# Six expert jobs in eight places, tokens stationary in the second products, two plain first steps, and network B's first products for all tokens at once

## The chip, the cores and the metric

The kernel runs as one program on the 8 cores of one Trainium2 chip, each core on its own 8 of the 64 batches. The metric is the device time of the slowest core in microseconds; lower is better.

## The reference, cut to what matters

```python
# x (64, 64, 256); label (64,) in 0..4; wi (5,256,1024), wo (5,1024,256)
# swi (2,256,1024), swo (2,1024,256); g1 (768,256), g2 (256,3); all float32
dense = lambda x, a, b: relu(x @ a) @ b
s0, s1 = dense(x, swi[0], swo[0]), dense(x, swi[1], swo[1])
eo = relu(einsum('bsd,bdf->bsf', x, wi[label])) ; eo = einsum('bsf,bfd->bsd', eo, wo[label])
gate_in = concatenate([eo[:, 0], s0[:, 0], s1[:, 0]], -1)        # token 0 of each batch
w = softmax(relu(gate_in @ g1) @ g2)                             # three weights a batch
out = x + eo * w[:, 0] + s0 * w[:, 1] + s1 * w[:, 2]
```

A core has 512 tokens (8 batches of 64). Every token passes through two shared networks, A (`swi[0]`, `swo[0]`) and B (`swi[1]`, `swo[1]`), and through the one expert that its batch's label names.

## The kernel before, in words

**Layout.** Features lie on the partitions: `x_raw` is 128 x (2 chunks of 256 features) x 512 tokens. A first product makes 128 of the 1,024 hidden features for n tokens, from 2 chunks of weights; this is one *step*, into one of 4 PSUM banks `hid`. ScalarE takes it out with ReLU (`relu`, L581). A second product (`project_*`) of the step adds its 128 features to the outputs: weights stationary, hidden tokens moving, outputs with features on the partitions again.

**Plain and split.** A plain product is one float32 matmul, which the trace shows as two records of its moving columns. A split product (`hidden_split` L333, `project_split` L364) takes both factors as fp32r halves (hi = ScalarE's copy, L615 for weights, L588 for hidden; lo = VectorE's difference, L726 and L720) and makes three fp32r matmuls, hi·hi, hi·lo, lo·hi, each one record of its columns. So 128 columns cost 256 column passes plain and 384 split, but a stationary block that serves 256 or 512 columns costs 2 or 4 times as much plain as an equal block of 128.

**Network A** (L472 to L480). The first PLAIN = 4 of 8 steps are plain, in two halves of 256 tokens (`hidden_half`, L352), straight from `raw_A[0]` and `x_raw` as they land. Steps 4 to 7 are split over 512 tokens. `project_A` (L383) follows LAG_A = 6 steps behind: 2 output chunks x 3 matmuls of 512 columns a step.

**The experts.** VectorE counts the labels and picks 5 *jobs* (`TAKES` = 4, 2, 2, 1, 1 batches; L760 to L804) so that any labels fit in 10 places of 64 tokens; GpSimd gathers each job's `wi` and `wo` (1 MB each) by an indirect DMA (`gather`, L283) and, with ScalarE, copies the batches' tokens to the places (`xs_raw`, L299, L642). Jobs 0 and 1 (2 batches, 128 tokens) are plain in both products (L348, L379); the big job (256 tokens) is split in both (L339, L370); the pair of 1-batch jobs runs side by side in the two column halves of the array with the tokens stationary: `hidden_pair` (L412), transposes back (`turn_hidden`, L428), `project_pair` (L439), transposes of its outputs (`turn_pair`, L451).

**Network B** (L548 to L576). All split, in two halves of 256 tokens: 16 steps of 6 matmuls of 256 columns, then as many of second products. Between them stand the gate's small products: `gate_known`, `gate_fold`, `gate_first`, `gate_logits` (L514 to L545). The weights that ScalarE and VectorE split go through three pairs of buffers (`wi`, `wo`, `wiB`).

**The end.** VectorE (L895 to L924), GpSimd (L315 to L321) and ScalarE (L695) add the four terms. The last quarter needs two VectorE operations after the last matmul (L904, L909), then a 128 KB store by SyncE.

**Order.** Every engine's order is written out by hand. TensorE first makes WARMUP = 2 matmuls on ones (L469), before the first loads land. SyncE issues x's first chunk by halves, `swi[0]` in five pieces, `swo[0]` in two (L255 to L262), waits for the big job's gathers, then loads B's weights, and after the last gather the gate's; ScalarE's queue issues the table of labels and x's other chunk (L654 to L656).

## Time and profile before

| what | us |
|---|---|
| median of 3 runs (lowest, highest) | 107.11 (107.04, 107.22) |
| profiled execution: span, slowest core (core 1) | 105.3 |
| profiled execution: spans of the 8 cores | 93.2 to 105.3 |
| median less that span (start and end around it) | 1.8 |
| TensorE busy, 606 matmul records | 99.6 |
| VectorE / ScalarE / GpSimd busy | 42.4 / 42.8 / 18.9 |
| HBM read / written | 16.11 / 0.52 MB |

The profiled execution has no time of its own in the record beside its span, so the table sets the span against the median of the runs. Durations are microseconds, unless marked ns; "x6" counts records. A matmul's duration in the trace is longer than the distance to the next, since matmuls are pipelined; the pace is a stretch divided by its records. "Granted clock" is the share of 2.4 GHz that TensorE was given.

### The profile page before, as it was taken

The page shows a single profiled execution, that of the slowest core. Times are in us where ns is not written, and L with a number is a line of the kernel's source. Part 1 is how long each engine was busy: PE and PEld are TensorE (multiplying, and loading weights), DVE is VectorE, ACT ScalarE, POOL GpSimd, SP SyncE. Part 2 cuts the span into 40 slices and gives each one's busy share as a digit, 9 for nine tenths or more (in the row PEclk, how much of TensorE's full clock was granted, in tenths as well). Part 3 has the DMA queues.
Part 4 walks back from the last instruction along what each step waited for, and adds up shares of the span by engine and source line. Part 5 has one row for each costly group of instructions (what it writes and reads, how often), then busy time and mean ns, then how long its engine had stood idle before and what let it go on. Part 6 is the DMA issues. An engine that isn't in the chain of part 4 may idle for free.

```text
span 105.3 us, 1665 instructions; the slowest of 8 cores (93.2 to 105.3 us)
## 1 busy us (share of the span) xinstructions
PE 99.6 (95%) x606; PEld 86.0 (82%) x606; DVE 42.4 (40%) x95; ACT 42.8 (41%) x97; POOL 18.9 (18%) x23
## 2 busy tenths in 40 slices
PE   6958999999999999999999999999999999999980
PEld 3427878888888999999999644986797999999970
DVE  0683499941000217441372600029041410489741
ACT  1304787270023294752627122284276110269300
POOL 5027600473000000337000000000000000048500
PEclk9999988888888888888888888888888888888888
DMA  2899999998994199329899807000000000000032
GB/s 71 178 236 314 372 314 367 317 324 224 280 236 180 22 302 386 123 56 352 233 296 311 324 28 300 0 0 0 0 0 6 0 0 0 0 6 0 3 119 81
DMA packets 4600, 16.74 MB, mean 159 GB/s; under 512 B 880, under 2 KB 2288, under 8 KB 3056
## 3 DMA queue, kind: packets, MB, share of 16 engines
q0 software_dynamic: 1440, 10.49, 31.7%
q1 hardware_dynamic: 2448, 5.58, 16.8%
q10 hardware_dynamic: 704, 0.57, 1.7%
q8 instruction: 5, 0.08, 0.3%
q14 instruction: 3, 0.02, 0.1%
HBM read 16.11 MB, written 0.52 MB: 158 GB/s over the span
## 4 chain that ended last, share of the span: by engine, by line
PE 89%; DMA 6%; SPq 1%; DVE 1%; issue 0%
PE hid L339 25%; PE out_bank L370 21%; PE job_bank L370 10%; PE hid L348 8%; PE job_bank L379 8%; DMA raw<-swi_in 6%; PE hid L358 5%; PE hid L424 4%; PE job_bank L445 4%; PE hid L436 1%; PE job_bank L534 1%; SPq L250 1%; PE job_bank L518 1%; DVE last L904 0%; PE job_bank L543 0%; DVE acc L909 0%
## 5 line engine op out<-in xcount | busy, mean ns | idle before, releaser
L720 DVE SCALAR_TENSOR_TENSOR h_lo<-hid,h_hi 128x256 fp32r<-128x256 f32 (+1 forms) x32 | 15.3, 489 | 20.3 <-ACT h_hi L588 20.0
L588 ACT ACTIVATE h_hi<-hid 128x256 fp32r<-128x256 f32 (+1 forms) x32 | 13.9, 440 | 20.1 <-PE hid L339 17.0
L370 PE MATMUL out_bank<-h_hi,wo_hi 128*128 128x256 f32 (+1 forms) x40 | 14.7, 368 | 0.0
L370 PE MATMUL out_bank<-h_lo,wo_hi 128*128 128x256 f32 (+1 forms) x40 | 14.2, 356 | 0.0
L370 PE MATMUL out_bank<-h_hi,wo_lo 128*128 128x256 f32 (+1 forms) x40 | 14.2, 355 | 0.0
L726 DVE TENSOR_TENSOR wo_lo<-raw,wo_hi 128x1024 fp32r<-128x1024 f32 x6 | 7.3, 1222 | 13.5 <-ACT wo_hi L615 13.5
L379 PE MATMUL job_bank<-h_plain,raw 128*128 128x128 f32 x64 | 11.3, 307 | 0.0
L348 PE MATMUL hid<-xs_raw,raw 128*128 128x128 f32 x64 | 11.1, 307 | 0.0
L588 ACT ACTIVATE h_plain<-hid 128x128 f32<-128x128 f32 x16 | 4.5, 281 | 14.8 <-PE hid L348 14.8
L348 PEld LDWEIGHTS hid<-xs_raw,raw 128*128 128x128 f32 x64 | 10.2, 222 | 0.3
L286 POOL DMA_INDIRECT raw<-wi_in,row_of x5 | 5.7, 1137 | 26.6 <-PE job_bank L379 19.1
L339 PE MATMUL hid<-x_hi,wiB_hi 128*128 128x256 f32 x32 | 10.2, 320 | 0.0
L379 PEld LDWEIGHTS job_bank<-h_plain,raw 128*128 128x128 f32 x64 | 10.0, 223 | 0.0
L339 PE MATMUL hid<-x_hi,wiB_lo 128*128 128x256 f32 x32 | 9.7, 304 | 0.0
L339 PE MATMUL hid<-x_lo,wiB_hi 128*128 128x256 f32 x32 | 9.7, 304 | 0.0
L370 PEld LDWEIGHTS out_bank<-h_hi,wo_hi 128*128 128x128 f32 x40 | 8.8, 220 | 1.1 <-issue 0.5
L315 POOL TENSOR_TENSOR acc<-e_out,gate 128x512 f32<-128x512 f32 x1 | 1.8, 1789 | 43.3 <-DVE gate L883 43.3
L358 PEld LDWEIGHTS hid<-x_raw,raw 128*128 128x128 f32 x32 | 6.0, 193 | 4.1 <-DMA raw<-swi_in 3.1
L370 PEld LDWEIGHTS out_bank<-h_hi,wo_lo 128*128 128x128 f32 x40 | 8.8, 220 | 0.7
L370 PEld LDWEIGHTS out_bank<-h_lo,wo_hi 128*128 128x128 f32 x40 | 8.8, 220 | 0.6
L358 PE MATMUL hid<-x_raw,raw 128*128 128x256 f32 x32 | 7.6, 386 | 1.6 <-DMA raw<-swi_in 1.6
L370 PE MATMUL job_bank<-h_hi,wo_hi 128*128 128x256 f32 x24 | 7.6, 318 | 0.0
(112 smaller groups left out, 181.5 us busy)
## 6 DMA issues: line engine op xcount, KB each, us to landing
raw<-swo_in SPq DMA_DIRECT2D x2, 512.0 KB, 9.7
raw<-swi_in SPq DMA_DIRECT2D x1, 1024.0 KB, 6.5
raw<-swo_in SPq DMA_DIRECT2D x1, 1024.0 KB, 9.2
raw<-swi_in SPq DMA_DIRECT2D x3, 256.0 KB, 6.7
g_sb<-g_in SPq DMA_DIRECT2D x1, 768.0 KB, 4.4
x_raw<-x_in SPq DMA_DIRECT2D x2, 128.0 KB, 4.3
raw<-swi_in SPq DMA_DIRECT2D x2, 128.0 KB, 3.9
x_raw<-x_in ACTq DMA_DIRECT2D x2, 128.0 KB, 4.5
```

The costliest lines, as they stand in the source:

```text
L286: pool.indirect_dma_start(raw_job[n][i][:, :], None, w, bass.IndirectOffsetOnAxis(row_of[:, RUNS[n]:RUNS[n] + 1], 0)).then_inc(gathered[n] ...
L315: pool.tensor_tensor(by_token(acc, 1), by_token(e_out, 1), gate_of(0), ALU.mult).then_inc(pool_step, 1)
L339: mm = pe.matmul(hid[s % HIDS][:, 0:n], w[:, o:o + P], x[:, c, x0:x0 + n], start=(c == 0 and i == 0), stop=(c == DC - 1 and i == 2))
L348: mm = pe.matmul(hid[s % HIDS][:, 0:n], w[:, o:o + P], x[:, c, x0:x0 + n], start=(c == 0), stop=(c == DC - 1))
L358: mm = pe.matmul(hid[f][:, half * HTOK:(half + 1) * HTOK], raw_A[0][:, o:o + P], x_raw[:, c, half * HTOK:(half + 1) * HTOK], start=(half = ...
L370: mm = pe.matmul(to[m], w[:, o:o + P], h[:, f, 0:n], start=(f == 0 and i == 0 and not (m and shared_bank)), stop=(f == FC - 1 and i == 2), ...
L379: mm = pe.matmul(to[m], w[:, o:o + P], h_plain[:, f, 0:n], start=(f == 0 and m == 0), stop=(f == FC - 1), skip_group_check=True)
L424: mm = pe.matmul(to[i * S:(i + 1) * S], xs_raw[:, c, x0:x0 + S], w[:, half, c], start=(c == 0), stop=(c == DC - 1), skip_group_check=True)
L445: mm = pe.matmul(job_bank[1][i * S:(i + 1) * S, 0:D], h_plain[:, f, i * S:(i + 1) * S], raw_job[n][1][:, f * D:(f + 1) * D], start=(f == 0 ...
L588: act.activation(to[:, chunk_of(s), 0:n], hid[s % HIDS][:, 0:n], ACT.Relu).then_inc(h_hi_done, 1)
L720: dve.scalar_tensor_tensor(out=h_lo[:, f, 0:n], in0=hid[s % HIDS][:, 0:n], scalar=0.0, in1=h_hi[:, f, 0:n].bitcast(F32), op0=ALU.max, op1= ...
L726: dve.tensor_tensor(lo[:, a:b], src[:, a:b], hi[:, a:b].bitcast(F32), ALU.subtract).then_inc(w_lo_done, 1)
```

## The change: what it does

- **Jobs.** Six jobs, `TAKES` = 2, 2, 1, 1, 1, 1, in exactly 8 places. They form four units: twins (jobs 2, 3), duo (job 0), duo (job 1), twins (jobs 4, 5). Places name batches instead of batches naming places. ScalarE copies two places, GpSimd six.
- **Tokens stationary.** In every second product the hidden tokens (128) are stationary and `wo`'s 256 output columns move, so outputs have tokens on the partitions. A duo's first product stays plain (`hidden_duo`), its second product is split (`project_duo`). Twins work as the pair did, but their outputs need no transposes.
- **A.** PLAIN = 2: two plain steps over 512 tokens, by chunk of x; six split ones. `project_A` starts after step 4. x is loaded whole, by chunk, all of it on SyncE's queue; `swi[0]` is laid out in the host for it.
- **B.** First products over 512 tokens (8 steps of 6 matmuls of 512 columns); second products in four blocks of 128 tokens, one PSUM bank each.
- **Experts' outputs** go to HBM in the order of tokens by an indirect DMA for each unit (`e_rows`) and are loaded back; x is loaded a second time with tokens on the partitions (`xt_in`).
- **Gate.** Token 0's rows are transposed (`turn_gate_in`), one gate for each partition; the sum is `add_term`, one VectorE operation for a term, and one for each block after its last matmul.
- WARMUP = 1; the split weights go through three pairs of buffers (`home`).

The diff, cut to its core:

```diff
-TAKES = (4, 2, 2, 1, 1)
-RUNS = (1, 2, 0, 3, 4)
...
+TAKES = (2, 2, 1, 1, 1, 1)
 JOBS = len(TAKES)
...
-BIG = 2
-PAIR = (3, 4)
...
-SMALLTOK = 2 * S
-
-PLAIN = 4
-WIA_ENDS = (0, 1, 2, 4, 6, 8)
-PLAIN_PIECE = (0, 1, 2, 2)
+TWINS1, DUO1, DUO2, TWINS2 = range(4)
+UNIT_JOBS = ((2, 3), (0,), (1,), (4, 5))
+UNIT_PLACE = (4, 0, 2, 6)
+PT = 2 * S
+
+PLAIN = 2
...
-WARMUP = 2
...
+WARMUP = 1
...
+WIA_ENDS = (0, PLAIN * P, 2 * PLAIN * P, H, H + Q, WCOL)
...
+    xt_in = dram("xt_in", [P, BLOCKS, D])
+    e_rows = dram("e_rows", [TOK, D], kind="Internal")
...
+        raw_A, raw_B = (raw[0], raw[1]), (raw[3], raw[7])
+        raw_job = [(raw[6], raw[7]), (raw[8], raw[0]), (raw[2], raw[4]), (raw[3], raw[5]), (raw[1], raw[4]), (raw[2], raw[5])]
...
+        A_to = [out_bank[k // 2][:, k % 2 * D:(k % 2 + 1) * D] for k in range(BLOCKS)]
+        B_to = [o[:, 0:D] for o in (*out_bank, *job_bank)]
...
+            for c in range(DC):
+                sp.dma_start(x_raw[:, c, :], x_in[c]).then_inc(x_loaded[c], 16)
+                load_wiA(c)
+            load_wiA(2)
+            load_wiA(3)
+            load_wiA(4)
...
+            sp.wait_ge(gathered[1][1], 16)
+            sp.wait_ge(hid_full, T1_KEEP + 2)
+            sp.dma_start(raw_B[0][:, :], block_of(swi_in[1], 0, WCOL)).then_inc(wB_loaded[0], 16)
+            sp.wait_ge(gathered[4][1], 16)
+            sp.wait_ge(w_lo_done, DUO1_WO + 2)
+            sp.dma_start(raw_B[1][:, :], block_of(swo_in[1], 0, WCOL)).then_inc(wB_loaded[1], 16)
             sp.dma_start(g1_sb[:, :, :], g1_in.rearrange("p (j n) -> p j n", n=D)).then_inc(g_loaded, 16)
             sp.dma_start(g2_sb[:, :, :], g2_in.rearrange("p (m k) -> p m k", k=K3)).then_inc(g_loaded, 16)
-            for m in range(DC):
-                sp.wait_ge(out_done, 1 + m)
-                sp.dma_start(out[1, m], acc[:, m, HTOK:TOK]).then_inc(stored, 16)
-            sp.wait_ge(stored, 16 * (1 + DC))
-
+            sp.wait_ge(hid_full, T2_KEEP + 2)
+            sp.dma_start(x_tok, xt_in).then_inc(xt_loaded, 16)
+            for u in range(4):
+                sp.wait_ge(e_written[u], 16)
+            sp.dma_start(e_out[:, :, :], e_rows.rearrange("(k p) d -> p k d", p=P)).then_inc(e_loaded, 16)
+            for k in (2, 3):
+                sp.wait_ge(out_done, 1 + k)
+                sp.dma_start(out[k], acc[:, k, :]).then_inc(stored, 16)
...
+            for i in range(2):
+                for j in UNIT_JOBS[TWINS1]:
+                    gather(j, i)
+            gather(0, 0)
+            gather(0, 1)
+            gather(1, 0)
+            pool.wait_ge(x_loaded[0], 16)
+            pool.wait_ge(x_loaded[1], 16)
+            for place in (0, 1, 2, 3, 6, 7):
+                pool.tensor_copy(xs_raw[:, :, place * S:(place + 1) * S], by_batch(x_raw, batch_at(pool, place))).then_inc(xs_rest_done, 1)
+            pool.wait_ge(hid_full, PLAIN)
+            pool.wait_ge(w_lo_done, A_WI + 3)
+            gather(1, 1)
+            gather(4, 0)
+            pool.wait_ge(hid_full, T1_KEEP + 2)
+            gather(5, 0)
+            pool.wait_ge(unit_done, TWINS1 + 1)
+            gather(4, 1)
+            gather(5, 1)
+            pool.wait_ge(e_rows_named, 1)
+            for u in range(4):
+                pool.wait_ge(unit_copied, u + 1)
+                to = bass.IndirectOffsetOnAxis(row_to[:, UNIT_PLACE[u] // 2:UNIT_PLACE[u] // 2 + 1], 0)
+                pool.indirect_dma_start(e_rows, to, unit_out[u % 2][:, :], None).then_inc(e_written[u], 16)
...
+            def project_A(f):
+                pe.wait_ge(w_lo_done, A_WO + 1 + f // FOUR)
+                pe.wait_ge(h_lo_done, splits_to(f))
+                for k in range(BLOCKS):
+                    for i, (h, w) in enumerate(((h_hi, home[1][0]), (h_lo, home[1][0]), (h_hi, home[1][1]))):
+                        mm = pe.matmul(A_to[k], h[:, f, k * P:(k + 1) * P], w[:, f * D:(f + 1) * D],
+                                       start=(f == 0 and i == 0 and k % 2 == 0), stop=(f == FC - 1 and i == 2), skip_group_check=True)
+                mm.then_inc(a_used, 1)
...
+            def project_B(k, *steps):
...
+                    for i, (h, w) in enumerate(((h_hi, home[0][0]), (h_lo, home[0][0]), (h_hi, home[0][1]))):
+                        mm = pe.matmul(B_to[k], h[:, f, k * P:(k + 1) * P], w[:, f * D:(f + 1) * D],
+                                       start=(f == 0 and i == 0), stop=(f == FC - 1 and i == 2))
+                    if f == FC - 1:
+                        mm.then_inc(block_done, 1)
...
+            def hidden_duo(u, four):
...
+                for g in range(FOUR):
+                    for c in range(DC):
+                        o = ((four * FOUR + g) * DC + c) * P
+                        mm = pe.matmul(hid[q % HIDS][:, g * PT:(g + 1) * PT], raw_job[j][0][:, o:o + P], xs_raw[:, c, x0:x0 + PT],
+                                       start=(g == 0 and c == 0), stop=(c == DC - 1), skip_group_check=True)
...
+            def project_duo(u):
...
+                    for i, (h, w) in enumerate(((a, hi), (b, hi), (a, lo))):
+                        mm = pe.matmul(unit_bank(u)[:, 0:D], h[:, f, 0:PT], w[:, f * D:(f + 1) * D],
+                                       start=(f == 0 and i == 0), stop=(f == FC - 1 and i == 2))
...
+            for c in range(DC):
+                pe.wait_ge(x_loaded[c], 16)
+                pe.wait_ge(wiA_loaded[c], 16)
                 for f in range(PLAIN):
+                    o = wiA_col(f, c)
+                    mm = pe.matmul(hid[f][:, :], raw_A[0][:, o:o + P], x_raw[:, c, :], start=(c == 0), stop=(c == DC - 1),
+                                   skip_group_check=True)
+                    if c == DC - 1:
+                        mm.then_inc(hid_full, 1)
+            hidden_A(2)
+            hidden_A(3)
+            hidden_A(4)
+            project_A(0)
+            hidden_A(5)
+            hidden_A(6)
+            project_A(1)
+            hidden_A(7)
+            hidden_twins(TWINS1, 0)
+            project_A(2)
+            hidden_twins(TWINS1, 1)
+            project_A(3)
+            turn_hidden(TWINS1, 0)
+            project_A(4)
+            turn_hidden(TWINS1, 1)
+            project_A(5)
+            hidden_duo(DUO1, 0)
+            project_A(6)
+            project_A(7)
+            project_twins(TWINS1)
+            hidden_duo(DUO1, 1)
+            hidden_duo(DUO2, 0)
+            project_duo(DUO1)
+            hidden_duo(DUO2, 1)
+            hidden_twins(TWINS2, 0)
+            project_duo(DUO2)
+            hidden_twins(TWINS2, 1)
+            turn_hidden(TWINS2, 0)
+            hidden_B(0)
+            turn_hidden(TWINS2, 1)
+            hidden_B(1)
+            project_twins(TWINS2)
+            hidden_B(2)
+            hidden_B(3)
...
+            for f in range(LAG, FC):
+                hidden_B(f)
+                project_B(0, f - LAG)
+            project_B(0, 4, 5)
+            project_B(1, 0)
+            project_B(0, 6, 7)
+            project_B(1, 1, 2)
+            turn_gate_in()
+            project_B(1, 3, 4)
+            gate_products()
+            project_B(1, 5, 6)
+            gate_hidden()
+            project_B(1, 7)
+            gate_logits()
+            project_B(2, *range(FC))
+            project_B(3, *range(FC))
...
+            relu_A(0)
+            relu_A(1)
+            relu_A(2)
+            act.wait_ge(woA_loaded[0], 16)
+            upper(A_WO)
+            relu_A(3)
+            relu_A(4)
+            act.wait_ge(woA_loaded[1], 16)
+            upper(A_WO + 1)
...
+            for i in range(3):
+                lower(A_WI + i)
+            low_A(0)
+            low_A(1)
+            low_A(2)
             lower(A_WO)
...
+            def add_term(k, n, src, g, to):
+                return dve.scalar_tensor_tensor(out=acc[:, k:k + n, :], in0=src, scalar=gate[:, g:g + 1], in1=to[:, k:k + n, :],
+                                                op0=ALU.mult, op1=ALU.add)
+            dve.wait_ge(xt_loaded, 16)
+            dve.wait_ge(e_loaded, 16)
+            for k in (0, 2):
+                ordered(add_term(k, 2, e_out[:, k:k + 2, :], 0, x_tok))
+                ordered(add_term(k, 2, s_out[:, k:k + 2, :], 1, acc))
+            for k in range(BLOCKS):
+                dve.wait_ge(block_done, k + 1)
+                add_term(k, 1, B_to[k].rearrange("p (k d) -> p k d", k=1), 2, acc).then_inc(out_done, 1)
```

## Rows read from the trace of the kernel before

**Rows 1.** each core: span and mean granted TensorE clock

```profile
core 1: 105.3 us, clock 0.838
...
core 6: 93.2 us, clock 1.000
```

**Rows 2.** the page: the chain that ended last, shares by engine

```profile
PE 89%; DMA 6%; SPq 1%; DVE 1%; issue 0%
```

**Rows 3.** TensorE, first records: start, duration (us), line, shape, count

```profile
1.00 3.72 PE L469 MATMUL hid<-ones 128*128 128x512 f32 x4 [1.00 <-POOL ones L280]
4.55 1.03 PE L358 MATMUL hid<-x_raw,raw 128*128 128x256 f32 x4
```

**Rows 4.** chain that ended last, in order of time: start, duration (us), what

```profile
8.30 5.45 PE hid L358 x24
...
18.72 1.57 PE out_bank L370 x6
...
21.87 6.30 PE out_bank L370 x24
...
48.63 0.53 PE job_bank L379 x4
...
53.16 0.80 PE hid L339 x6
...
59.56 2.26 PE hid L424 x8
61.83 1.02 PE job_bank L370 x6
...
66.92 0.53 PE hid L436 x4
...
70.39 4.36 PE job_bank L445 x32
...
80.84 0.67 PE job_bank L518 x8
...
89.46 0.94 PE job_bank L534 x8
...
102.29 0.43 DVE last L904
102.75 0.42 DVE acc L909
```

**Rows 5.** SyncE's queue: start, duration (us) of its DMA issues

```profile
3.06 0.91 SPq L250 DMA_DIRECT2D raw<-swi_in x2
4.00 1.34 SPq L262 DMA_DIRECT2D raw<-swo_in x2
```

**Rows 6.** DMA issues between 3.9 and 4.4 us: KB, us to landing

```profile
raw<-swo_in SPq DMA_DIRECT2D x1, 512.0 KB, 8.5
raw<-swi_in SPq DMA_DIRECT2D x1, 256.0 KB, 7.3
```

**Rows 7.** ScalarE around the first second products

```profile
12.73 1.66 ACT L588 ACTIVATE h_hi<-hid 128x512 fp32r<-128x512 f32 x3
14.28 1.05 ACT L615 ACTIVATE wo_hi<-raw 128x1024 fp32r<-128x1024 f32 x1
```

**Rows 8.** VectorE there

```profile
15.95 1.22 DVE L726 TENSOR_TENSOR wo_lo<-raw,wo_hi 128x1024 fp32r<-128x1024 f32 x1
```

**Rows 9.** core 1, windows: us, TensorE busy, granted clock, DMA share, GB/s

```profile
14.00:15.00 1.00, 1.00 (x5) 0.84 1.04 315
```

**Rows 10.** the same view of core 7

```profile
9.00:10.00 1.00, 1.00 (x3) 0.50 1.07 328
...
12.00:13.00 1.00, 1.00 (x5) 0.82 1.03 279
```

**Rows 11.** the page: gathers of expert weights, median us to landing

```profile
raw<-wi_in,row_of POOLq DMA_INDIRECT x5, 9.4
raw<-wo_in,row_of POOLq DMA_INDIRECT x5, 10.9
```

More of the change, by code:

```diff
@@ L364, in project_split @@
-            def project_split(s, to, n, shared_bank, chunks=range(DC)):
-                f = chunk_of(s)
-                for m in chunks:
-                    o = f * D + m * P
-                    for i, (w, h) in enumerate(((wo_hi, h_hi), (wo_hi, h_lo), (wo_lo, h_hi))):
-                        mm = pe.matmul(to[m], w[:, o:o + P], h[:, f, 0:n],
-                                       start=(f == 0 and i == 0 and not (m and shared_bank)),
-                                       stop=(f == FC - 1 and i == 2), skip_group_check=True)
-                mm.then_inc(h_used, 1)
@@ new lines, in hidden_twins @@
+            def hidden_twins(u, half):
+                q = (T1_KEEP if u == TWINS1 else T2_KEEP) + half
+                hid_free(q)
+                if half == 0:
+                    if u == TWINS1:
+                        pe.wait_ge(xs_twins1_done, 2)
+                    else:
+                        pe.wait_ge(xs_rest_done, 6)
+                to = hid[q % HIDS][:, :].rearrange("p (g q) -> p g q", q=P)
+                for c in range(DC):
+                    for i, j in enumerate(UNIT_JOBS[u]):
@@ new lines, in gate_products @@
+            def gate_products():
+                pe.wait_ge(g_loaded, 48)
+                pe.wait_ge(unit_copied, TWINS2 + 1)
+                pe.wait_ge(hid_taken, G_IN + 1)
+                for j in range(K3 * DC):
+                    g = j % GROUPS
+                    mm = pe.matmul(gate_parts[g * GROUP:(g + 1) * GROUP, :], gate_in[:, j, :], g1_sb[:, j, :],
+                                   start=(j < GROUPS), stop=True, tile_position=(0, g * GROUP), skip_group_check=True)
+                mm.then_inc(parts_done, 1)
@@ L660, in _ @@
             for c in range(DC):
-                for half in range(HALVES):
-                    act.wait_ge(x_loaded[half][c], 16)
+                act.wait_ge(x_loaded[c], 16)
                 act.activation(x_hi[:, c], x_raw[:, c], ACT.Copy).then_inc(x_hi_done, 1)
-            slots = []
-            def look_up(first, end):
-                act.wait_ge(placed, 1)
-                slots.extend(columns(act, b) for b in range(first, end))
-            beside = {s: [] for s in range(STEPS)}
-            for k, s in ((A_WI, 0), (A_WI + 1, 0), (A_WO, 3), (A_WO + 1, 4)):
-                beside[s].append(lambda k=k: upper(k))
@@ L700, in _ @@
-            for s in range(STEPS):
-                n = s // FC - 1
-                if s < PAIR0_STEP or s >= B0:
-                    relu(s, TOK if s < FC else HTOK if s >= B0 else tokens(n)[1])
-                elif s < PAIR0_STEP + PAIRH:
-                    keep_pair(s - PAIR0_STEP)
-                else:
-                    relu_pair(s - PAIR0_STEP - PAIRH)
-                for fn in beside[s]:
-                    fn()
-            act.wait_ge(half_done, 1)
-            act.dma_start(out[0].rearrange("c p t -> p c t"), acc[:, :, 0:HTOK]).then_inc(stored, 16)
+            for i in range(3):
+                act.wait_ge(wiA_loaded[2 + i], 16)
+                upper(A_WI + i)
@@ new lines, in _ @@
+            relu_A(6)
+            relu_A(7)
+            keep_twins(TWINS1, 0)
+            keep_twins(TWINS1, 1)
+            relu_twins(TWINS1, 0)
+            relu_twins(TWINS1, 1)
+            relu_duo(DUO1, 0)
+            act.wait_ge(gathered[0][1], 16)
+            act.wait_ge(hid_full, FC)
+            upper(DUO1_WO)
+            upper(DUO1_WO + 1)
+            act.wait_ge(a_used, FC)
+            for i in range(DC):
+                a = act.activation(s_out[:, 2 * i:2 * i + 2, :], out_bank[i][:, :].rearrange("p (k d) -> p k d", d=D), ACT.Copy)
@@ new lines, in _ @@
+            relu_B(0)
+            relu_twins(TWINS2, 1)
+            relu_B(1)
+            act.wait_ge(wB_loaded[1], 16)
+            upper(B_WO)
+            upper(B_WO + 1)
+            copy_unit(TWINS2)
+            relu_B(2)
+            relu_B(3)
+            for s in range(4, FC):
+                relu_B(s)
+            take(G_IN, gate_in[:, :, :], hid[G_IN % HIDS][:, 0:K3 * DC * GROUP].rearrange("p (j t) -> p j t", t=GROUP), ACT.Copy)
+            take(G_HIDDEN, gate_h[:, :, :, :], hid[G_HIDDEN % HIDS][:, 0:DC * B].rearrange("p (m o b) -> p m o b", o=1, b=B)
+                 .to_broadcast([P, DC, P // B, B]))
```

818 lines of the change are left out of this document (308 added, 510 removed).

## The prediction

> **What bounds the kernel now.** I read the cores first. Core 1 takes 105.3 us at a mean clock of 0.838, core 6 takes 93.2 at 1.000 [rows 1]: the metric is set by cores whose clock is reduced, so TensorE's work must be priced at that clock. Then the chain of waits: TensorE holds 89% of it and DMA 6% [rows 2]. Then its pieces in order of time [rows 4]. From 8.30 us, when the third piece of A's first weights has come, to the last second product, TensorE's pieces follow each other with hardly a gap; behind them stand two VectorE operations of 0.43 and 0.42, and the store. So whatever takes records from TensorE counts in full, and what the other engines do counts only where TensorE would wait for it. The time is paid in moving columns: 6 records of 256 columns take 0.80 (133 ns each), 24 of 512 take 6.30 (262 ns each), and 4 float32 records of 128 columns take 0.53 (133 ns each, two records for each product) [rows 4]. Which operand is stationary does not show in these paces; the second products of the pair already move weights against stationary tokens.
>
> The profiled execution has only its span, 105.3; the median is 1.8 above it. I make the sum on the span and add the same 1.8.
>
> **The sum, from the first second product of A on.** I take that product as the mark, since before it the two kernels are bound by loads and after it by TensorE. It starts at 18.72 [rows 4].
>
> *Start of the mark.* Of A, the new kernel has done five first steps when it gets there, the old one seven. The chain to it is no longer TensorE's own, but loads, ScalarE and VectorE. The last piece of A's first weights was issued at about 3.5 and landed after 7.3, at 10.8; the first half of its second weights, issued at 4.0, after 8.5, at 12.5 [rows 5, 6]. The bytes ahead of both are the same in the new order (x 0.5 MB, weights 1.0 MB), so I keep the times; the gathers start some 0.6 us earlier, since the naming chain is three small VectorE operations shorter. ScalarE then takes that last piece (0.55, as one of the three 128x512 in rows 7) until 11.4, the first three steps (1.66) until 13.0, and the half of the second weights (1.05) until 14.0 [rows 7]; VectorE subtracts it in 1.22 [rows 8]. The mark comes at 15.3. TensorE would be ready sooner: the first split step needs 1.0 MB landed (about 8.9, since it was 0.9 MB at 8.30 in rows 4), one ScalarE and one VectorE operation, so it starts at 10.2; three split steps at full clock, 18 records at 0.227 (5.45 / 24, a float32 record of 256 columns costs what an fp32r one of 512 does), end at 14.3. So there is a new wait of about 1.0 on TensorE; everything else of the kernel stands behind it in TensorE's queue. Bounds: 14.3 (no such wait) and 16.9 (both second-weight loads delayed like a gather, 10.9 from issue in rows 11, instead of 8.5). I take 15.3: **-3.4**.
>
> *First steps left behind the mark.* Before, one step (6 records of 512), now three (18): 12 x 0.262 = **+3.15**.
>
> *A's second products and B's first.* A: 48 records of 512 (12.6) become 96 of 256 (12.8). B's first products go the other way, from 96 of 256 to 48 of 512. B's second products stay 96 of 256. **0.0**.
>
> *Experts.* Before: jobs 0 and 1 are 2 jobs x 2 products x 8 steps x 2 chunks x 2 records = 128 records of 133 ns, 17.1; the big job 96 records of 133, 12.8; the pair 2 x 2.26 + 2 x 0.53 + 4.36 = 9.9; its output's two transposes 0.3. Together 40.1. After: the duos' first products 64 records, 8.5; their split second products 2 x 8 x 3 = 48 records, 6.4 (plain they would be 64); the twins 2 x 9.9 = 19.9. Together 34.8: **-5.3**. This is the core of the change: the places go from 10 to 8, no expert token is split in its first product, but a second pair-shaped unit is paid, which costs 9.9 for 128 tokens where a duo costs 7.5.
>
> *Changes of shape.* After a piece of the pair the next 6 records take 1.02 instead of 0.80 [rows 4]. There are about three more such places: **+0.7**, between 0 and 1.2.
>
> *Gate.* Before 8 + 4 + 8 + 4 records, now 6 transposes and 12 + 4 + 4 records. At 0.67 for 8 wide and 0.94 for 8 small ones [rows 4] both come to about 2.6: **0.0**. Its handoffs have second products of block 1 between them (0.4 to 0.8 each), and ScalarE's broadcast copy before the logits may show by 0.3; the high bound is 1.
>
> *Tail.* One VectorE operation behind the last matmul instead of two (0.43 and 0.42 in rows 4), the store still 128 KB: **-0.45**.
>
> Sum: -3.4 + 3.15 - 5.3 + 0.7 - 0.45 = -5.3. Span 100.0, median 107.11 - 5.3 = **101.8**.
>
> **What I cost at nothing, and its cover.** By adding the records up, the new TensorE timeline is: twins' first half at 23.3, duo 1 at 35.3, twins' second products until 45.0, second twins at 54.6, B's first step at 62.9, B's second products from 75.7, the gate's transposes at 85, end near 97.4.
> - *Gathers*: twelve of 1 MB instead of ten. Six more issues (about 1 us each) stand ahead of GpSimd's copies, which end near 23; the first copies are wanted at 35. Rows 9 show 315 GB/s while the DMA engines are full, 3.3 us a MB. Until the second twins start, 12.6 MB must have come (x, A, ten gathers), 40 us from about 5 on: 45 against 54.6. The last two second weights wait for the twins' end at 45 and land 9.4 to 10.9 later [rows 11], for 66.6; B's second weights are queued on SyncE behind the fifth job's, at 56, wanted split at 75.7. If this cover were gone, TensorE would wait by the difference.
> - *The experts' outputs* go to HBM and back: second twins done at 70.9, copy and issue until 72.5, a write and a 512 KB load that, priced like gathers at worst, take 9.4 each and end at 91; at best the write is like the last store (landed 2.1 after the VectorE operation before it, 103.2 to 105.3 [rows 4]) and the load about 3, and end at 78. Little else is moving then, so I take 80 against 85.
> - *VectorE at the end*: four 128x512 terms and the gate need about 4.5 us and have 48 records, 6.4 us, beside them; the last block waits for none.
> - *ScalarE and VectorE* take a 512-column step in 0.55 and 0.7 where TensorE needs 1.58.
>
> **Rivals.**
> 1. *The clock starts low.* After WARMUP = 2 the first plain records run at the upper level (4 in 1.03 us at 4.55), while the warm-up's own records, four in 3.72 us, are at the lower one, 1.2 GHz [rows 3]. Halved, the warm-up ends near 2.8 and TensorE idles until about 5. Core 7, after sparse work, shows a granted clock of 0.50 at 9 us and only after 12 us the way back to 1.00, although TensorE was busy all through both of these windows [rows 10]. If the plain steps run at 1.2 GHz, they are 8 records of 0.9 and last from 5.0 to 12.2; three split steps bring the mark to 16.1 at best, 17.4 if the first is slow too: +0.8 to +2.1, so 102.6 to 103.9. If only the first four plain records run low (5.0 to 8.6), the first split step starts at 10.5, and the wait ahead of the mark hides it all: that case is in my forecast. The Trainium skill, "TensorE: Matmul & The Clock Gate", under "What's actually happening", has the low clock as the default that activity releases; by that rule, which speaks against a shorter warm-up, the sum would be 102.6 or above, and rows 3 and 10 agree with it in kind. Chance 0.17.
> 2. *Slower than before: supply.* TensorE waits for the second twins' gathers at 54.6. From a lateness of 5.3 us the kernel is slower than before; that is 12.6 MB by 59.9, a pace under 230 GB/s where rows 9 show 315. At 200 GB/s they come at 68, 13 late: 115. For it: 2 MB more are moved in the same time and all 8 cores draw on the memory at once. Against it: the trace shows the full pace on such a stretch. Chance 0.06.
> 3. *The way through HBM is late.* Landing at 91 instead of 80 stops TensorE for 6 at the gate's transposes, 107.8; at 86 to 88 it costs 1 to 3, 103 to 105. Chance 0.07.
> 4. *The front wait is not there or the clock falls later.* The mark at 14.3 gives 100.8. The fall to about 0.81 came between 14 and 15 us [rows 9]; each microsecond that it comes later gives 0.19. A chip whose cores all stay like core 6 would give some 12 less. The Trainium skill, same page, under "Seeing it yourself", describes a limiter that takes a whole die down under dense matmuls; here cores of the same profile stood at 0.838 and 1.000. Chance 0.10, nearly all of it near 100.5.
>
> The forecast itself has 0.60, from 100.9 to 102.6; all that is left is slower or faster within those bounds.
>
> **How the numbers follow.** Likeliest 101.8. Downwards the range takes in rival 4 and the absent shape changes, 99.9; upwards all of rival 1 and the mild half of rival 3, 104.2. That leaves out rival 2 and the bad end of 3. Faster by over 0.2% (about what a measurement of this kernel can tell from none): the forecast, rivals 1 and 4, most of 3, together 0.91; within it 0.02; slower 0.07.
>
> **What would show it.** The first second product of A at 15 to 16 with TensorE idle about 1 us before it, and VectorE's subtraction of A's second weights named as releaser. Plain records of 512 columns at 0.43 or at 0.85 apart tell rival 1. 48 and 64 records of 133 ns for the duos. No wait of TensorE on a gather, and the transposes of the gate without idle time. One VectorE operation after the last matmul. I am wrong if TensorE's idle time after 16 us exceeds 2, or if records of 256 columns with tokens stationary are not 133 ns apart.

## The result, and the profile after

The changed kernel takes 93.2 us (median of 4 runs, 92.84 to 102.83); the kernel before took 107.16 beside it (4 runs, 107.04 to 107.29). The ratio is 0.8689, with a 95% interval from 0.8639 to 0.8738. The forecast was 101.8 with a range down to 99.9: the sign was right, the size was not, and the time lies outside the range.

One thing is needed to read the numbers. Cores 0 and 1, 2 and 3, 4 and 5, 6 and 7 share their clock's fate: in an execution such a pair either keeps a mean granted clock near 1.00 or falls to about 0.83. I call the latter a *fallen pair* and an execution without one *clear*. The 102.83 above had cores 2 to 5 at 0.838 to 0.841, with spans of 100.1 to 100.7, and the others at 1.00 with 90.5 to 91.0; the other three were clear.

The cores of the profiled execution after, to be set against [rows 1]:

```profile
core 1: 90.9 us, clock 0.991
core 2: 91.1 us, clock 1.000
...
core 6: 90.5 us, clock 1.000
```

No core is at 0.83 any more. The page of core 2, the slowest:

```profile
PE 84.1 (92%) x536; PEld 64.6 (71%) x536; DVE 40.1 (44%) x77; ACT 34.7 (38%) x57; POOL 20.7 (23%) x27
...
PE 90%; DMA 4%; issue 1%; DVE 1%; SPq 0%
```

606 matmul records became 536, and TensorE still holds the chain, 90% of it where it was 89% [rows 2]. The chain of waits of core 2 (start, duration, what), against [rows 4]:

```profile
1.18 3.24 DMA raw<-swi_in
...
4.56 6.67 PE hid L439 x8
11.23 4.11 PE hid L311 x18
...
15.51 1.70 PE out_bank L330 x12
...
33.51 1.79 PE hid L365 x16
...
38.16 3.60 PE job_bank L425 x32
41.77 3.77 PE hid L365 x32
...
81.59 5.86 PE job_bank L349 x48
...
87.47 0.48 DVE twin_h L819
```

From 4.56 on the order of the work is as forecast: no gather and no transfer through HBM stands in the chain, and TensorE has no gap above 0.12 between the second twins (60.81) and the last record. The mark is at 15.51. Two places differ. The eight plain records take 6.67, 0.83 each; and from TensorE's end at 87.44 to the end of the span it is 3.66, where core 1 of before had 3.03.

To see what the work alone gives, cores of equal clock must be compared. At the full clock that is core 6 of before, of whose chain these are three pieces (start, duration, what):

```profile
17.59 1.36 PE out_bank L370 x6
...
32.10 0.45 PE job_bank L379 x4
32.55 0.45 PE hid L348 x4
```

Its mark stands at 17.59 and its span is 93.2 [rows 1]; after, core 6 takes 90.5 and the slowest core 91.1. So at the full clock the gain is 2.7 on this core, 2.1 to the slowest one, and not 14. Over all clear executions (with those of the experiments below) the kernel before takes 96.2 to 100.0 and the changed one 92.8 to 94.5; where a pair has fallen it is 106.9 to 108.4 before and 102.3 to 103.9 after. At equal clock the change is worth some 3 to 5 us; the other nine or more are the clock. That it is more than core 6 gains is probably due to the start: in 22 of the 33 clear executions of before (sets 2, 3 and 5 below) the slowest core has a mean clock of 0.965 or 0.982, as core 7 of the profile before, with its stretch at 0.50 [rows 10]. The changed kernel does its plain steps at 1.2 GHz and still has its mark at 15.51. No run isolates this part.

### The profile page after: what moved, and what is told of

Its sections match the earlier page's. It is cut to its first block, busy times and chain, and to the rows that moved or that the text cites. A ratio compares the mean times of both kernels' runs of the same rounds, so it can differ in the third digit from the quotient of the medians.

```text
span 91.1 us, 1378 instructions; the slowest of 8 cores (90.5 to 91.1 us)
## 1 busy us (share of the span) xinstructions
PE 84.1 (92%) x536; PEld 64.6 (71%) x536; DVE 40.1 (44%) x77; ACT 34.7 (38%) x57; POOL 20.7 (23%) x27
## 4 chain that ended last, share of the span: by engine, by line
PE 90%; DMA 4%; issue 1%; DVE 1%; SPq 0%
PE hid L311 21%; PE out_bank L330 13%; PE hid L400 8%; PE hid L365 8%; PE job_bank L425 8%; PE out_bank L349 7%; PE hid L439 7%; PE job_bank L380 7%; PE job_bank L349 6%; DMA raw<-swi_in 4%; PE hid L412 2%; PE job_bank L496 1%; PE hid L513 1%; PE hid L485 1%; DVE twin_h L819 1%
## 5 line engine op out<-in xcount | busy, mean ns | idle before, releaser
L661 DVE SCALAR_TENSOR_TENSOR h_lo<-hid,h_hi 128x512 fp32r<-128x512 f32 x18 | 12.3, 690 | 12.3 <-ACT h_hi L540 11.6
L678 DVE TENSOR_TENSOR home_lo<-raw,home_hi 128x1024 fp32r<-128x1024 f32 (+1 forms) x13 | 14.1, 1104 | 6.9 <-ACT home_hi L570 6.6
L540 ACT ACTIVATE h_hi<-hid 128x512 fp32r<-128x512 f32 x18 | 10.7, 596 | 14.5 <-PE hid L311 9.8
L570 ACT ACTIVATE home_hi<-raw 128x1024 fp32r<-128x1024 f32 (+1 forms) x13 | 12.1, 954 | 2.1 <-DMA raw<-swi_in 2.0
L311 PE MATMUL hid<-x_hi,home_hi 128*128 128x512 f32 x28 | 11.7, 418 | 0.0
L311 PE MATMUL hid<-x_lo,home_hi 128*128 128x512 f32 x28 | 11.0, 392 | 0.0
L311 PE MATMUL hid<-x_hi,home_lo 128*128 128x512 f32 x28 | 10.9, 391 | 0.0
L330 PE MATMUL out_bank<-home_hi,h_hi 128*128 128x256 f32 x32 | 9.6, 300 | 0.2 <-issue 0.2
L330 PE MATMUL out_bank<-home_hi,h_lo 128*128 128x256 f32 x32 | 9.0, 282 | 0.0
L330 PE MATMUL out_bank<-home_lo,h_hi 128*128 128x256 f32 x32 | 9.0, 282 | 0.0
```

The costliest lines, as they stand in the source:

```text
L311: mm = pe.matmul(hid[q % HIDS][:, 0:n], w[:, o:o + P], x[:, c, x0:x0 + n], start=(c == 0 and i == 0), stop=(c == DC - 1 and i == 2))
L330: mm = pe.matmul(A_to[k], h[:, f, k * P:(k + 1) * P], w[:, f * D:(f + 1) * D], start=(f == 0 and i == 0 and k % 2 == 0), stop=(f == FC - 1 ...
L540: act.activation(to, frm, how).then_inc(hid_taken, 1)
L570: act.activation(hi[:, a:b], src[:, a:b], ACT.Copy).then_inc(w_hi_done, 1)
L661: dve.scalar_tensor_tensor(out=to, in0=frm, scalar=0.0, in1=upper_part.bitcast(F32), op0=ALU.max, op1=ALU.subtract).then_inc(h_lo_done, 1)
L678: dve.tensor_tensor(lo[:, a:b], src[:, a:b], hi[:, a:b].bitcast(F32), ALU.subtract).then_inc(w_lo_done, 1)
```

## The experiments

Five sets of runs, each on one chip and beside the kernel before. The tendency of pairs to fall differs so much between sets, and even on one chip between two of them, that counts are compared within a set only. "After" is the changed kernel. The theories named in the expectations are, in short: by **W** the clock stays up because of the new *work* (its order and shapes from the front on), by **S** because of the *start*, WARMUP = 1 in place of 2, whatever follows. By **X** the falls are the chip's, whatever the kernel. L and P, where the late expectations name them, are guesses on where the exceptions to S come from.

**Set 1: which part keeps the clock up.** The kernel before: 107.3 (11 executions, 106.95 to 107.58), 31 of 44 pairs fallen, none clear.

After with the long warm-up (e1):

```diff
-WARMUP = 1
+WARMUP = 2
```

> The changed kernel with WARMUP = 2, as before the change; nothing else. Theory S (start): the fall of the clock depends on how the first plain products run. With the longer warm-up they run at the upper level (records of 512 columns 0.43 apart instead of 0.83), and the cores then fall to about 0.81 near 14 us as in the kernel before: 101 to 103 us, clocks near 0.84 on most cores. Theory W (work): the new order of work as a whole draws less, the warm-up is nothing: clocks near 1.00 in most runs, 91 to 93 us, some 1 to 2 us faster or equal since the plain steps are no longer slow. Theory X (chance of the chip): as the changed kernel, whatever the warm-up.

102.81 (6 executions); 8 of 24 pairs fell, and one execution was clear, 93.08. This meets neither theory: S had most cores near 0.84, W had 91 to 93 us in most executions, and fewer pairs fell than in the kernel before with the same warm-up (31 of 44). In the clear execution the plain steps ran at the upper level (core 3, start, duration, records):

```profile
5.02 3.76 PE L439 MATMUL hid<-x_raw,raw 128*128 128x512 f32 x8 [0.24 <-DMA raw<-swi_in]
```

So plain steps at the upper level do not by themselves bring a pair down. They gain nothing either: the slowest core takes 91.0, where the changed kernel with its slow plain steps takes 91.1.

Before with the short one (e2):

```diff
-WARMUP = 2
+WARMUP = 1
```

> The kernel before with WARMUP = 1; nothing else. Theory S: the plain steps of A start at 1.2 GHz, the cores no longer fall to 0.81: clocks near 1.00, 95 to 98 us (core 6 of the profile before, never reduced, has a span of 93.2; core 7, with a stretch at 1.2 GHz, 96.1; 2 us lie around the span). Theory W: still falls, 107 us or 1 to 2 more. Theory X: as W.

98.5, ratio 0.9169 (0.9119 to 0.9219), by an edit of one digit; 3 of 24 pairs fell, four of six executions clear at 97.88 to 98.7, the two others 107.91 and 108.35. The start of its slowest core (start, duration, records):

```profile
1.00 2.08 PE L469 MATMUL hid<-ones 128*128 128x512 f32 x2 [1.00 <-POOL ones L280]
4.46 2.07 PE L358 MATMUL hid<-x_raw,raw 128*128 128x256 f32 x4 [1.38 <-DMA raw<-swi_in]
```

Four plain records of 256 columns in 2.07, where [rows 3] had them in 1.03: after the short warm-up the plain steps run at 1.2 GHz, here as in the changed kernel. That makes its first records slower, and it gains 9 us all the same, on this chip.

After, unchanged (e3):

> The changed kernel as it is, for the share of its runs in which cores fall. All theories: about 93 us with clocks of 1.00 in most runs; where four cores fall to about 0.84, near 103 us. Theory X expects the share of fallen runs to be like that of the two other kernels sent with it.

103.05; 7 of 32 pairs fell, two executions clear (93.03, 94.47), the others 102.54 to 103.88. Beside e2's 3 of 24 the new work fell no more rarely than the old work with the same start; so at WARMUP = 1 it adds no protection that shows. But beside e1's 8 of 24 the short warm-up adds none that shows to the new work either. It also shows that the 93.2 of the result is not what every chip gives.

**Set 2: more doses of the start.** A chip on which the kernel before itself was mostly clear: 98.3, 3 of 36 pairs fallen.

> The changed kernel with WARMUP = 4, so that TensorE has records without a break from 1 us to the first split steps. Theory S (a core pair falls to about 0.83 near 10 to 15 us when both its cores run without a break at the upper clock in the start): most pairs fall, as in the kernel before (there 31 of 44 pairs), and hardly any execution is without a fallen pair, so about 102.5 to 103.5 us. Theory W (the changed work draws less): as the changed kernel, 9 of 48 pairs fallen.

e4 (after, WARMUP = 4): 9 of 20 pairs fell, one execution clear (93.05), the rest 103.33 to 103.97.

> The changed kernel without any warm-up. Theory S: TensorE starts at 1.2 GHz and the plain steps (8 records of 0.83 us) keep it there until 11 us as with one warm-up product, so the fall is as rare or rarer than the 9 of 48 pairs of the changed kernel; executions without a fallen pair take 93 us, or up to 1 more if the clock rises later. Theory W: no difference from the changed kernel in either. A rival of the start: without a warm-up the rise comes later and steeper, and more pairs fall.

e5 (after, WARMUP = 0): none of 20 fell; 94.2 (92.97 to 94.65), ratio 0.9668 (0.955 to 0.9787).

e4 is the reverse of e2: on a chip that let nearly all pairs be, and beside none of 20 in e5 and in e7 (below, WARMUP = 1), a longer start brings nearly every execution of the faster kernel down to 103.

e6, before with a pause of TensorE in A's plain steps:

```diff
             for half in range(HALVES):
+                if half:
+                    pe.wait_ge(wiA_loaded[4], 16)
```

> The kernel before with WARMUP = 2, but its second half of the plain steps also waits for the fifth piece of A's first weights (landing at 10.8 us), so TensorE pauses for about 2 us in a start that is otherwise at the upper clock. Theory S: the pause breaks the stretch, pairs fall more rarely than 31 of 44, and executions without a fallen pair take about 95 us. If what counts is instead the low clock of the plain steps alone, the pairs fall as before: 107 to 108 us.

Ratio 1.0133 (1.0066 to 1.0199), 1 of 20 pairs fallen. With 3 of 36 beside it this says nothing on falls. Its clear executions take 97.76 to 98.32, not the 95 expected. Repeated in set 3, on a chip quieter still, it gave 1.0014 (0.9957 to 1.007; none of 48 fallen beside 1 of 68) and again nothing on falls, so a cost of the wait is not shown either:

> The kernel before with its pause of about 2 us in the plain steps, once more, for a chip on which the kernel before has many fallen pairs. Theory S (an unbroken stretch at the upper clock on both cores of a pair): clearly fewer pairs fall than in the kernel before on the same chip. A rival that only the level of the clock in the plain steps counts: as many. On a chip where the kernel before has few, it tells nothing.

e7, the duos' second products without one of their three parts (hidden hi times weights lo), so the output is less exact; 16 records fewer:

```diff
-for i, (h, w) in enumerate(((a, hi), (b, hi), (a, lo))):
+for i, (h, w) in enumerate(((a, hi), (b, hi))):
...
```

> The changed kernel without the third product (upper hidden half times lower weight half) of the duos' second products: 16 records of 256 columns fewer, which leaves a part of the product out. If TensorE's records bound the kernel there, it is faster by 16 x 120 ns = 1.9 us at the full clock (2.1 at the reduced one). If a load or the experts' way through HBM bounded it behind the duos, it gains under 0.5.

92.27, ratio 0.9562 (0.9488 to 0.9635). TensorE ends at 86.22 instead of 87.44 in the profile of the changed kernel, 1.2 earlier, where 16 records of 120 ns are 1.9. The rest is read from its chain of waits:

```profile
43.38 0.93 POOL raw L258
...
44.62 11.85 DMA e_rows<-unit_out,row_to
...
56.55 0.10 ACT unit_out L576
...
57.57 0.63 PE hid L412 x4
```

The first unit's output stands on GpSimd's queue behind the last two gathers, and its write lands 11.85 after it was issued; ScalarE waits for that before it reuses the buffer, and TensorE waits for ScalarE. This way through HBM was a rival at the *end* of the kernel. There it is in time; it is at the *first* unit that it is close to being the next bound.

**Set 3: edits of the work, all quiet** (before 97.49, 1 of 68 pairs fallen; none fell in these three, nor in e11).

e8, the wait ahead of the mark: ScalarE and VectorE take A's second weights before the hidden units of step 2.

```diff
-            relu_A(2)
             act.wait_ge(woA_loaded[0], 16)
             upper(A_WO)
+            relu_A(2)
...
```

> The changed kernel, but ScalarE takes the first half of A's second weights before step 2's hidden features, and VectorE subtracts it before that step's. In the changed kernel's slower starts (its plain steps at 1.2 GHz) the chain to the first second product of A runs over step 2, ScalarE, VectorE. If that chain sets the start of the rest, the mark comes 0.3 to 1 us sooner and the time falls as much (93.1 to about 92.5 where no core pair falls). If TensorE itself (three split steps until 15.3) sets it, under 0.2.

93.36, ratio 0.9626 (0.9557 to 0.9695). Its mark is at 15.25, where e9, with the old order there, has it at 15.56. In the time nothing shows. By its expectation that is the case where TensorE's own steps set the mark; e16 and e18 below, which differ by this edit alone, are 0.14 apart with overlapping ranges.

e9, the tail: VectorE finishes blocks 0 and 1 before the terms of 2 and 3.

```diff
-            for k in range(BLOCKS):
-                dve.wait_ge(block_done, k + 1)
-                add_term(k, 1, B_to[k]...
+                for b in (k, k + 1):
+                    dve.wait_ge(block_done, b + 1)
+                    add_term(b, 1, B_to[b]...
```

> The changed kernel, but VectorE finishes blocks 0 and 1 (with their last term) before it begins the terms of blocks 2 and 3, so the first store (256 KB) is issued some 1.5 us sooner. If the store of the last block lands late (2.9 us from its issue against 1.7 before the change) because three stores stand together, the end comes 0.8 to 1.2 us sooner: about 92.1 without a fallen pair. If the landing is long for another reason (the form of the output's rows), no change.

92.98, ratio 0.9563 (0.9505 to 0.9622). The view of the DMA issues, of after and then of e9 (what, count, size, us to landing):

```profile
out<-twin_h ACTq DMA_DIRECT2D x1, 256.0 KB, 2.8
out<-twin_h SPq DMA_DIRECT2D x2, 128.0 KB, 2.9
```

```profile
out<-twin_h ACTq DMA_DIRECT2D x1, 256.0 KB, 2.7
out<-twin_h SPq DMA_DIRECT2D x2, 128.0 KB, 2.0
```

The last stores land 2.0 after their issue instead of 2.9, and from TensorE's end (87.49) to the span's (90.4) it is 2.9, where e8, with the old tail, has 3.7. In the time it is 0.4 below e8 and not at the 92.1 expected, and the old tail is not always long: in e3, the changed kernel itself, the last stores landed after 2.0 and the tail of the slowest core was 2.7.

e10, both, with the first unit's write ahead of the last two gathers, and WARMUP = 0:

```diff
-            pool.wait_ge(unit_done, TWINS1 + 1)
-            gather(4, 1)
-            gather(5, 1)
...
             for u in range(4):
+                if u == 1:
+                    gather(4, 1)
+                    gather(5, 1)
```

> Both reorders, no warm-up product (WARMUP = 0), and the first unit's output is written to HBM ahead of the last two gathers of the same queue. Theory S: no core pair falls in any execution, or hardly one, where the changed kernel's own form has fallen pairs on this chip; 91.3 to 92.3 us. If the reorders give nothing, 93 to 94.5, as without a warm-up alone.

92.41 (92.18 to 93.19), ratio 0.9522 (0.9468 to 0.9577), the lowest of this set, though its range overlaps that of e9.

**Set 4: the doses again, on a chip where pairs fall** (before 107.45, 30 of 44 pairs fallen, none of 11 executions clear).

> The version with both reorders and no warm-up, again. Theory S: no fallen pair, 92.2 to 93.2 us on any chip. Theory X (falls are the chip's, not the start's): falls as often as the changed kernel on the same chip.

e12 (the kernel of e10): 102.67, 15 of 28 pairs fallen, one of seven executions clear (92.56). This is S's clear failure: the changed kernel beside it (e15) has 6 of 28.

> The changed kernel with WARMUP = 4, TensorE unbroken at the upper clock from the warm-up into the split steps. Theory S: the most fallen pairs of all that share its work (9 of 20 before on a chip where the kernel before had 3 of 36). Theory X: as the changed kernel.

e13 (after, WARMUP = 4): 103.23, 21 of 24 fallen.

> The kernel before with WARMUP = 1. Theory S: fewer fallen pairs than the kernel before, 97 to 98.7 us without one. Theory X: as many as the kernel before.

e14 (before, WARMUP = 1): 108.23, 9 of 28 fallen, one clear at 98.36. Fewer pairs fell than in before, as S has it, but six of seven executions still had one, and with a fallen pair it takes 108.04 to 110.01: the edit that gave 9 us in set 1 gives none in the median here.

> The changed kernel itself, on the chip of the other three. Without a fallen pair 92.8 to 94.5 us, with one 102.5 to 103.9. Theory S: between e12 and e13 in its share of fallen pairs.

e15 (after): 102.5, 6 of 28 fallen, one clear at 93.33. S had it between e12 and e13; it is below both.

The windows of e12 show what a fall is (window, length, busy time and records of PE, PEld, DVE, ACT, POOL, granted clock, DMA share, GB/s). Core 0, which did not fall, then core 2 and core 4, which did:

```profile
12.00:13.00 1.00, 1.00 (x6) 0.82 (x5) 1.00 (x2) 1.00 (x2) 0.93 (x1) 1.00 1.10 318
...
30.00:80.00 50.00, 49.89 (x365) 40.51 (x363) 18.58 (x22) 20.98 (x33) 6.58 (x6) 1.00 0.66 221
```

```profile
12.00:13.00 1.00, 1.00 (x6) 0.82 (x5) 1.00 (x2) 0.95 (x1) 0.69 (x2) 0.81 0.93 294
...
30.00:80.00 50.00, 50.00 (x314) 40.32 (x313) 16.39 (x18) 19.70 (x31) 6.62 (x7) 0.81 0.70 223
```

```profile
13.00:17.00 4.00, 4.00 (x25) 3.53 (x24) 3.81 (x9) 2.63 (x5) 2.81 (x3) 1.00 0.99 366
17.00:18.00 1.00, 1.00 (x6) 0.81 (x5) 0.83 (x6) 0.34 (x1) 0.00 (x0) 0.83 1.02 353
...
30.00:80.00 50.00, 50.00 (x312) 40.24 (x311) 16.45 (x18) 19.60 (x31) 5.86 (x6) 0.81 0.67 221
```

Core 2 fell before 12.00 and core 4 at 17. Core 0 was as busy (49.89 of 50 us) and stayed at 1.00 to the end. In the three traces that show falls (before, e12, e13) they come between 10 and 17 us. That a pair which has come through does not fall later is read from the means: no core of any execution on record has one between 0.85 and 0.96.

**Set 5: the chip of set 4 some time later** (before 98.88, 2 of 52 pairs fallen). Nothing fell in the three.

> The version of e10 and e12 with WARMUP = 1. Without a fallen pair 92.2 to 92.8 us. Theory L (the missing warm-up raised the falls): as few fallen pairs as the changed kernel, about 22% where the kernel before has about 70%. Theory P (the missing wait ahead of A's second products raised them): about half of the pairs, as in e12.

e16 (e10 with WARMUP = 1): 92.4 (92.18 to 92.93), ratio 0.9581 (0.9512 to 0.9651).

> The changed kernel without a warm-up and without the reorders. Theory L: about half of the pairs fall where the kernel before has 70%. Theory P: about 22%.

e17 (after, WARMUP = 0): 93.32 (93.09 to 93.64), ratio 0.9682 (0.963 to 0.9734).

> The changed kernel with VectorE's order of the end and the first unit's write ahead of the last two gathers, but its own order in the start and WARMUP = 1. Both theories: about 22% of the pairs; 92.4 to 92.9 us without one, 0.5 below the changed kernel, the gain of the store.

e18 (e16 without e8's edit): 92.54 (92.39 to 92.94), ratio 0.9604 (0.9556 to 0.9652).

With no falls to count, this set tells nothing of the clock, and the theories behind e12's failure stay open. It does give the better kernel: e16 takes 92.4 where e17 beside it takes 93.32 and after, in other sets, 92.8 to 94.5 in clear executions. How often its pairs fall where pairs fall was not tried.

## Why the prediction was right or wrong

**The step that failed is the first one**: "so TensorE's work must be priced at that clock". I took the reduced clock of [rows 1] for a property of the chip and left the other case to rival 4, "A chip whose cores all stay like core 6 would give some 12 less", inside a chance of 0.10, "nearly all of it near 100.5". Its size was near (107.11 less 12 is 95; measured 93.2); that the change itself could bring it about was not considered, though [rows 1] show 0.838 and 1.000 in one execution: the two are alternatives, and something chooses. In the result three of four executions had no fallen pair. That was in part luck: in sets 1 and 4 the same kernel has only 3 of 15 executions clear, and its medians there, 103.05 and 102.5, lie inside the range of the prediction.

**What chooses.** Fallen pairs in the two sets in which pairs fell often:

| kernel, WARMUP | set 1 | set 4 |
|---|---|---|
| before, 2 (as it was) | 31 of 44 | 30 of 44 |
| before, 1 (e2, e14) | 3 of 24 | 9 of 28 |
| after, 2 (e1) | 8 of 24 | |
| after, 1 (e3, e15) | 7 of 32 | 6 of 28 |
| after, 4 (e13) | | 21 of 24 |
| e10's kernel, 0 (e12) | | 15 of 28 |

Either part of the change alone lowers the falls: the short warm-up under the old work (the first two lines) and, by the one small set that tests it, the new work under the old warm-up (8 of 24 against 31 of 44). Both together fall no more rarely than either. So neither W nor S holds as it was put. At WARMUP = 1 old and new work fall alike, 23% and 22%; for the new work 2 (33%) and 1 (22%) can't be told apart, and only a warm-up of 4 shows, here at 88% and in e4 with 9 of 20 beside none of 20. That a shorter start is always better fell too, with e12: 0 is worse than 1 there, or its reordering is. Those two were changed together and no run tells them apart on a chip where pairs fall. For the time all four pairs must stay up: in these two sets before is clear in none of 22 executions, before with WARMUP = 1 in 5 of 13, the changed kernel in 3 of 15. Why a slower start spares a pair is not settled. Of the 27 pairs of before that were clear in these sets, 20 had a core at a mean clock of 0.965 to 0.982, as a stretch at 1.2 GHz near the start gives (core 7 in [rows 10]); that fits, but is a correlation, and beside it stands e1's clear execution, whose plain steps on core 3 ran at the upper level.

The Trainium skill, "TensorE: Matmul & The Clock Gate", "Seeing it yourself", describes a limiter to 13/16 of the clock that takes the whole die once a third core runs dense matmuls. The level agrees (0.81 in the windows). Its reach and its condition do not: here one pair falls while the other pair of its die stays at 1.00, and eight dense cores often lose nothing (none of 24 pairs in e9). By that rule every execution of either kernel would have been near 102 to 107; the measurement decides.

**The sum, at the clock at which it was made.** e13 fell on all cores between 10 and 12 us and so has the work of after at the reduced clock from the split steps on (only its warm-up differs). Its chain (start, duration, what):

```profile
1.00 6.71 PE hid L432 x8
7.71 3.43 PE hid L439 x8
11.15 4.72 PE hid L311 x18
15.86 1.63 PE out_bank L330 x12
17.49 3.15 PE hid L311 x12
...
22.25 1.58 PE hid L311 x6
23.83 2.26 PE hid L400 x8
...
36.25 2.13 PE hid L365 x16
...
41.59 4.36 PE job_bank L425 x32
45.95 4.49 PE hid L365 x32
50.44 3.20 PE job_bank L380 x24
...
88.06 1.18 PE job_bank L496 x12
...
91.23 0.67 PE hid L513 x4
91.90 6.54 PE job_bank L349 x48
...
98.47 0.48 DVE twin_h L819
```

| | before, reduced | predicted | e13, reduced | core 6 before, full | after, full |
|---|---|---|---|---|---|
| mark | 18.72 | 15.3 | 15.86 | 17.59 | 15.51 |
| mark to TensorE's end | 83.5 | 82.1 | 82.6 | 72.6 | 71.9 |
| tail | 3.03 | 2.6 | 2.66 | 3.0 | 3.66 |
| span | 105.3 | 100.0 | 101.1 | 93.2 | 91.1 |

- *First steps behind the mark*, +3.15: 3.15 and 1.58 for 18 records, less the 6 of before: 3.15. Right.
- *Experts*, 34.8: the twins take 4 x 2.26 and 2 x 4.36, with 0.53, 0.53, 0.53 and 0.68 between (20.0), the duos' first products 2.13, 4.49 and 2.13 (8.75), their second 3.20 and 3.42 (6.6). Together 35.4. The 0.6 above the forecast are three pieces that follow a change of shape (4.49, 3.42, 0.68 for 4.27, 3.20, 0.53), so they belong to the next term; the records themselves cost what was forecast.
- *Shapes*, +0.7: summed over the whole chain, pieces behind a change of shape cost some 2.0 more than their records in e13 and some 1.2 in before. That is +0.8.
- *Gate*, 0.0: in e13 its four pieces take 0.53, 1.18, 0.41 and 0.67, together 2.8; in before they take 2.45 (0.67 and 0.94 in [rows 4], and the two shown below, from the chain of before). The +0.3 and the shapes are what the stretch behind the mark is over.

```profile
83.32 0.41 PE job_bank L526 x4
...
91.32 0.43 PE job_bank L543 x4
```

- *Cover*: gathers landed 12.8 and 16.8 after their issue in the changed kernel, far later than [rows 11], and still hidden, as forecast.
- *Rival 1* came true in its mechanism and not in its price. On the slowest core all eight plain records run at 1.2 GHz (6.67; on core 1 they take 5.34), which was to bring the mark to 16.1 at best; its own terms, 12.2 and 18 records of 0.227, give 16.3. It came at 15.51, because the records started at 4.56 and not 5.0 and took 0.83 and not 0.9 each; the upper level was back within the first split step, as the best case had it (records of core 2, start and duration):

```profile
4.56 6.67 PE L439 MATMUL hid<-x_raw,raw 128*128 128x512 f32 x8 [1.49 <-DMA raw<-swi_in]
10.66 0.80 PE L311 MATMUL hid<-x_hi,home_hi 128*128 128x512 f32 x1
11.30 0.39 PE L311 MATMUL hid<-x_lo,home_hi 128*128 128x512 f32 x1
11.53 0.39 PE L311 MATMUL hid<-x_hi,home_lo 128*128 128x512 f32 x1
```

  0.23 apart from 11.30 on, 0.83 before. The new wait ahead of the mark is 0.17 on this core and 0.64 on core 0, where VectorE's subtraction releases it as named: the slow plain steps took the place of the wait of 1.0. In e13 the plain records start only at 7.71, behind the longer warm-up, and its mark at 15.86 has no such wait either, so the forecast path to 15.3 was not seen at the reduced clock.
- *Tail*, -0.45: right at the reduced clock (2.66), wrong at the full one, +0.6. The cover that I named, 48 records "6.4 us", is 5.86 there, and VectorE is idle for only 0.38 of it (after, core 2):

```profile
85.82 0.88 DVE L819 SCALAR_TENSOR_TENSOR twin_h<-out_bank,gate,twin_h 128x256 f32<-128x256 f32 x2
86.61 0.47 DVE L819 SCALAR_TENSOR_TENSOR twin_h<-job_bank,gate,twin_h 128x256 f32<-128x256 f32 x1
87.47 0.48 DVE L819 SCALAR_TENSOR_TENSOR twin_h<-job_bank,gate,twin_h 128x256 f32<-128x256 f32 x1 [0.38 <-PE job_bank L349]
```

  Three of the four blocks are finished only from 85.82 on, so 384 KB of stores are on their way when the last 128 KB is issued. e9, which finishes two blocks earlier, has a tail of 2.9; but e3 has 2.7 with the old order, so the 0.6 is not a fixed cost.

With fallen pairs the forecast of 101.8 stands beside 102.3 to 103.9 measured; within that case its terms hold to about 1 us: 0.56 at the mark, 0.5 in shapes and gate.

## What to carry to other kernels

A metric that is the slowest of several cores, whose clocks differ in one execution, has two prices for each instruction; forecast both, and ask what in the change could move a core from one to the other, its first microseconds included. Before a change is credited with a gain, compare cores of equal clock: here 14 us of gain are 3 to 5 of work and the rest is the clock. And repeat an edit on a second chip: one digit in the warm-up gave 9 us on one and nothing in the median on another. What is hidden behind TensorE at a reduced clock has less cover when the clock is full; here that was 6.54 against 5.86 us for VectorE's last terms.

## What was not expected of the hardware

- The clock falls by pairs of cores, between 10 and 17 us in the three traces that show it, and in some executions of a kernel but not in others. Its frequency depends on the chip and the hour: the kernel before had 30 of 44 pairs fallen on one chip, and 2 of 52 on the same chip later.
- After a warm-up of two records at 1.2 GHz (2.07 us) and 1.5 us without work, eight float32 records ran at 1.2 GHz too, though the profile prints a granted clock of 1.00 over them: the distance between records is the surer sign.
- An indirect write of a unit's output took 11.85 us to land behind two gathers of 1 MB in e7; the same write took 10.3 in the changed kernel, where the median of the four is 6.7.
